# A softmax in two halves of 512 columns, in two of the four attention layers of an eight-layer stack

## The chip, the cores and the metric

The kernel runs on all 8 cores of one Trainium2 chip. Each core takes an eighth of the batch (8 sequences of 64 tokens) and all weights; the cores exchange nothing. The metric is the device time in microseconds (us) of the slowest core, and the median over several executions.

## The reference, cut to what matters

Four attention layers and four expert layers alternate, on a stream x of 64 sequences, 64 tokens and 128 features. The change is in the attention of the first two attention layers, with 16 heads of width 8 and 64 keys per sequence.

```python
# first attention layer (A0 in the kernel)
q = (xn @ q_w + q_b).reshape(B, T, H, dh)
k = (xfn @ k_w + k_b).reshape(B, N, H, dh)
v = (xfn @ v_w + v_b).reshape(B, N, H, dh)
att = jnp.einsum('bthd,bnhd->btnh', q, k) / np.float32(np.sqrt(dh))
w = jax.nn.softmax(att, axis=2)
y = jnp.einsum('btnh,bnhd->bthd', w, v).reshape(B, T, D)
# second one (A1): the same with a clip before the softmax, and a projection
attn = jnp.clip(attn, -CLAMP, CLAMP)
attn = jax.nn.softmax(attn, axis=-1)
x = jnp.einsum('bhqk,bhkd->bqhd', attn, v).reshape(B, Nq, Cq)
return x @ Wo + bo
# around each layer
x = x + jnp.tanh(g_xattn[1]) * _L1_xattn_ref(_layernorm(x, axis=-1), ctx_768, ...)
```

## The kernel before, in words

A core's 512 tokens are 4 tiles of 128 rows. They are worked on in two groups of two tiles (g is 0 or 1). The phases are A0, F0, A1, F1, A2, F2, A3, F3: A is attention, F an expert layer. A group goes through the phases in order, and while one group is in attention the other is in the experts: A1 of group 0 stands beside F0 of group 1, A1 of group 1 beside F1 of group 0. A0 of group 0 has no experts beside it, and A0 of group 1 has the first chunks of F0 of group 0.

Every engine has one queue, in which instructions run in the order in which they were written. That order is fixed when the program is built: each part of a phase is a generator that yields a planned moment (`START[p, g]` plus an offset) before each of its steps, and `in_turn` always lets the generator with the earliest moment write next. A moment only sets the place in the queue. On the chip, an instruction waits for its semaphores, and what is behind it on its engine waits too.

One tile of the attention of A0 and A1 (names and lines in `small_tensor`, `small_scalar`, `small_vector`) goes like this. TensorE makes the scores of 16 heads by 64 keys in two PSUM banks of 512 columns (L612, L711). VectorE takes the maximum over the keys of each head (`highest`, L833; in A1 also a clamp, L836), and subtracts it (`shift`, L845 in A0, L842 in A1); the scores of the next tile use the same banks, so they wait for this shift. ScalarE takes the exponentials (`probs`, L785), TensorE turns them in 8 transposes (`turned`, L719), ScalarE copies them from PSUM (`turned`, L790), and TensorE multiplies them with the values (`weighted`, L728). VectorE divides by the sums (L850, L852) and adds to the stream (L598).

The experts beside it work by chunks: two matmuls (L1481, L1482), tanh on ScalarE (L1538), two VectorE instructions (L1575, L1582), mostly a product on GpSimd (POOL, L1565), and a matmul down (L1496). The matmul L1481 of a chunk waits for L1582 of the chunk two before. The routing weights are made by small VectorE instructions (L1636 to L1748 and others) and spread over the partitions by L1462, which ScalarE copies at L1528.

Of the kernel before, what the change touches and what calls it, by code (L numbers as in the profile page):

```python
# [17 lines left out]
ALU = mybir.AluOpType  # L18
# [4 lines left out]
P = 128  # L23
# [138 lines left out]
def allocate(nc, ctx, A, out):  # L162
# [37 lines left out]
    K.max_steps = signal("max_steps", {A0: TG, A1: 2 * TG, A2: TG, A3: 2 * TG})  # L200
    K.shift_ready = signal("shift_ready", per(TG, *ATTENTION))
    K.probs_ready = signal("probs_ready", per(TG, *ATTENTION))
    K.pT_psum = signal("pT_psum", per(TG, *ATTENTION))
    K.pT_ready = signal("pT_ready", per(TG, *ATTENTION))
# [493 lines left out]
def small_tensor(nc, pe, K, p, g):  # L698
# [3 lines left out]
    def scores(i):  # L702
        pe.wait_ge(K.kbd_ready.sem, K.kbd_ready.value(p, g, i + 1))
        if i:
            pe.wait_ge(K.shift_ready.sem, K.shift_ready.value(p, g, i))
# [51 lines left out]
    yield at + 5.9  # L757
    turned(0)
# [3 lines left out]
    weighted(0)  # L762
    yield at + 8.1
    turned(1)
# [14 lines left out]
def small_scalar(nc, act, K, p, g):  # L779
# [39 lines left out]
def small_vector(nc, dve, K, p, g):  # L819
    V, at = K.v[p], START[p, g]  # L820
    per_tile = K.max_steps.counts[p] // TG

    def scores_of(i):
        lo, hi = S_SMALL[i]
        return K.ps[:, lo:hi + 1, :].rearrange("p b (h k) -> p (b h) k", k=SEQ)
# [1401 lines left out]
```

## Time and profile before

| | us |
|---|---|
| median of 2 runs | 355.91 |
| the two runs | 355.29 and 356.54 |
| the profiled execution, device time | 355.22 |
| span of its slowest core (core 6) | 353.4 |
| spans of all cores | 350.1 to 353.4 |
| busy in that span: TensorE (PE), VectorE (DVE), ScalarE (ACT), GpSimd (POOL) | 274.2, 215.6, 126.4, 110.1 |

In a timeline row the columns are the start, the duration, engine, line, operation, what it writes and reads, shapes, and how many instructions are merged; square brackets hold the idle time of the engine before it and who ended it. In the chain of waits each row is a start, a duration and what the work that ended last was held by. A matmul in float32 is shown as two instructions. The attention of A0 runs at about 22 to 44 us (group 0) and 46 to 70 us (group 1), that of A1 at about 114 to 140 us and 154 to 178 us.

### The profile page before, as it was taken

How to read it: one execution, taken by the hardware profiler on the slowest of the kernel's cores; microseconds unless marked ns; L12 is line 12 of the kernel's file. 1: busy time of each engine (PE TensorE's matmuls, PEld its weight loads, DVE VectorE, ACT ScalarE, POOL GpSimd, SP SyncE). 2: the span in 40 equal slices, each digit the busy share in tenths (PEclk: the TensorE clock that was granted, in tenths of full speed). 3: DMA queues.
4: the chain of work that ended last, by engine and by line, in shares of the span. 5: the costliest groups of instructions: out<-in, count | busy, mean ns of one | idle time of the engine just before them, and what ended most of it. 6: DMA issues, size and time to landing. Idle time of an engine off the chain costs nothing.

```text
span 353.4 us, 5134 instructions; the slowest of 8 cores (350.1 to 353.4 us)
## 1 busy us (share of the span) xinstructions
PE 274.2 (78%) x1830; PEld 200.8 (57%) x1830; DVE 215.6 (61%) x672; ACT 126.4 (36%) x288; POOL 110.1 (31%) x160
## 2 busy tenths in 40 slices
PE   0436767899996999889997899699957987675653
PEld 0223425666684678657875689477734763463353
DVE  7218347833579664888588865756555664775264
ACT  0321512444443463235422543144324523541431
POOL 0345020040455523723341531453023413212110
PEclk9999955989999999899999999989987998885768
DMA  7979100000000000070000000000000000000000
GB/s 151 321 249 336 44 0 2 0 2 2 0 2 1 0 2 0 2 287 33 2 0 2 0 3 2 1 1 2 2 1 0 2 0 0 0 3 15 0 0 15
DMA packets 4072, 13.10 MB, mean 37 GB/s; under 512 B 1200, under 2 KB 2064, under 8 KB 3664
## 3 DMA queue, kind: packets, MB, share of 16 engines
q1 hardware_dynamic: 4048, 12.78, 11.3%
q8 instruction: 14, 0.23, 0.3%
q14 instruction: 10, 0.08, 0.1%
HBM read 12.52 MB, written 0.26 MB: 36 GB/s over the span
## 4 chain that ended last, share of the span: by engine, by line
PE 45%; issue 22%; DVE 15%; POOL 11%; ACT 6%; POOLq 0%; DVEq 0%; ACTq 0%
PE ps L1481 7%; PE ps L1482 6%; PE ps L1496 5%; POOL attn L688 4%; PE ps L711 3%; PE ps L1462 3%; POOL work L1565 3%; PE ps L612 2%; PE ps L719 2%; PE ps L728 1%; DVE raw L1927 1%; POOL attention_rstd L552 1%; POOL raw L552 1%; DVE work L1575 1%; PE ps L897 1%
## 5 line engine op out<-in xcount | busy, mean ns | idle before, releaser
L1565 POOL TENSOR_TENSOR work<-work 128x256 f32<-128x256 f32 x64 | 46.9, 744 | 86.0 <-DVE work L1582 56.4
L1575 DVE SCALAR_TENSOR_TENSOR work<-work,ps 128x256 f32<-128x256 f32 x88 | 36.7, 417 | 47.3 <-ACT work L1538 47.0
L1496 PE MATMUL ps<-work,raw 128*128 128x256 f32 x176 | 52.9, 392 | 3.5 <-POOL work L1565 3.0
L1538 ACT ACTIVATE work<-ps 128x256 f32<-128x256 f32 x88 | 33.6, 384 | 54.5 <-PE ps L1482 54.3
L1481 PE MATMUL ps<-yT_expert,raw 128*128 128x256 f32 x144 | 46.8, 408 | 4.4 <-DVE work L1582 4.3
L1482 PE MATMUL ps<-yT_expert,raw 128*128 128x256 f32 x144 | 45.0, 396 | 0.0
L1582 DVE SCALAR_TENSOR_TENSOR work<-work,ps 128x256 f32<-128x256 f32 x88 | 36.8, 418 | 2.5
L1496 PEld LDWEIGHTS ps<-work,raw 128*128 128x128 f32 x176 | 30.7, 193 | 8.5 <-POOL work L1565 4.0
L1481 PEld LDWEIGHTS ps<-yT_expert,raw 128*128 128x128 f32 x144 | 25.1, 198 | 12.5 <-DVE work L1582 7.6
L1482 PEld LDWEIGHTS ps<-yT_expert,raw 128*128 128x128 f32 x144 | 28.8, 200 | 4.3
L1528 ACT ACTIVATE work<-ps 128x512 f32<-128x512 f32 x32 | 19.1, 598 | 19.8 <-PE ps L1462 19.7
L552 POOL TENSOR_TENSOR expert_rstd<-expert_rstd,minus_half 128x2 f32<-128x2 f32 x10 | 7.0, 704 | 43.5 <-DVE expert_rstd L531 42.8
L688 POOL TENSOR_TENSOR attn<-kT,diag 128x512 f32<-128x512 f32 x16 | 17.2, 1101 | 8.6 <-ACT kT L665 5.6
L1559 POOL TENSOR_TENSOR work<-yT_expert,work 128x256 f32<-128x256 f32 x16 | 11.5, 730 | 14.5 <-PE ps L1482 11.1
L552 POOL TENSOR_TENSOR raw<-raw,minus_half 128x4 f32<-128x4 f32 (+1 forms) x6 | 5.5, 920 | 31.2 <-DVE raw L1975 19.9
L833 DVE TENSOR_REDUCE attn<-ps 128x16 f32<-128x1024 f32 x8 | 9.8, 1222 | 8.0 <-PE ps L711 7.9
L552 POOL TENSOR_TENSOR attention_rstd<-attention_rstd,minus_half 128x2 f32<-128x2 f32 x8 | 5.6, 700 | 26.1 <-DVE attention_rstd L531 26.1
L1854 PE MATMUL ps<-ident,raw 128*128 128x128 f32 x32 | 7.1, 356 | 8.2 <-DVE raw L1927 7.0
L577 PE MATMUL ps<-ident,attention_yt 128*128 128x128 f32 x16 | 4.0, 340 | 10.9 <-DVE attention_yt L535 10.9
L535 DVE TENSOR_SCALAR attention_yt<-X,attention_mv,attention_rstd 128x128 f32<-128x128 f32 x16 | 4.8, 342 | 12.4 <-POOL attention_rstd L552 12.3
L711 PE MATMUL ps<-attn 64*64 64x512 f32 x64 | 12.3, 849 | 0.0
L1895 ACT ACTIVATE raw<-ps,cols 128x256 f32<-128x256 f32 x16 | 8.3, 562 | 9.8 <-PE ps L1854 9.8
(247 smaller groups left out, 522.4 us busy)
## 6 DMA issues: line engine op xcount, KB each, us to landing
raw<-in_experts SPq DMA_DIRECT2D x3, 1152.0 KB, 23.1
raw<-in_experts SPq DMA_DIRECT2D x4, 768.0 KB, 10.4
raw<-in_experts SPq DMA_DIRECT2D x2, 960.0 KB, 11.2
w_x<-in_w_x SPq DMA_DIRECT2D x1, 896.0 KB, 16.5
w_c<-in_w_c SPq DMA_DIRECT2D x1, 576.0 KB, 8.0
raw<-in_experts_up SPq DMA_DIRECT2D x1, 512.0 KB, 8.5
raw<-in_experts_down SPq DMA_DIRECT2D x1, 512.0 KB, 9.4
rows<-in_rows SPq DMA_DIRECT2D x1, 408.0 KB, 5.7
```

What stands on the lines that cost most here:

```text
L552: pool.tensor_tensor(out, source, K.minus_half[:, 0:source.shape[1]], ALU.pow).then_inc(ready, 1)
L688: last = pool.tensor_tensor(V.kbd[i][:, y, :, :], K.kT[p][:, t, y, :].unsqueeze(1).to_broadcast([P, HP, SEQ]), K.diag[:, :].unsqueeze(2).t ...
L711: last = mm(bank[banks[x]][half(y), :], V.q[half(x), i * P + y * SEQ:i * P + (y + 1) * SEQ], kbd[half(x), y, :], start=True, stop=True)
L1481: mm(bank[:, 0:GC], weight(K, p, j, 0), moving, start=True, stop=True)
L1482: mm(bank[:, GC:2 * GC], weight(K, p, j, 1), moving, start=True, stop=True).then_inc(K.gu_psum.sem, 1)
L1496: nc.tensor.matmul(d_bank[:, 0:GC], weight(K, p, j, 2), V.prod[chunk_number(p, g, j) % PRODS], start=j == 0, stop=j == J - 1).then_inc(K.d ...
L1528: act.activation(V.c[:, 2 * k:2 * k + 2, :], K.bank[R_BANK].rearrange("p (r q) -> p r q", r=2), ACT.Copy)\
L1538: act.activation(V.th[n % 2], K.bank[n % 2][:, 0:GC], ACT.Tanh, scale=0.5).then_inc(K.th_ready.sem, 1)
L1559: pool.tensor_tensor(V.yc[r % YCS], yT[:, :], V.c[:, r, :], ALU.mult).then_inc(K.yc_made.sem, 1)
L1565: pool.tensor_tensor(prod, prod, V.c[:, r, :], ALU.mult).then_inc(K.hid_made.sem, 1)
L1575: dve.scalar_tensor_tensor(out=V.gate[n % 2], in0=V.th[n % 2], scalar=1.0, in1=bank[:, 0:GC], op0=ALU.add, op1=ALU.mult).then_inc(K.gate_m ...
L1582: dve.scalar_tensor_tensor(out=V.prod[n % PRODS], in0=V.gate[n % 2], scalar=0.5, in1=bank[:, GC:2 * GC], op0=ALU.mult, op1=ALU.mult).then_ ...
```

## The change

In A0 and A1, each of the two heads-of-8 halves (one PSUM bank each) of a tile gets its own maximum, clamp, shift, exponential, group of four transposes and copy. A2 and A3 are as before, and so is every matmul. The semaphores count twice as many steps, and the moments of the steps are new. The scores of the second tile still wait for both shifts of the first, and `weighted` for both copies.

```diff
-    K.max_steps = signal("max_steps", {A0: TG, A1: 2 * TG, A2: TG, A3: 2 * TG})
-    K.shift_ready = signal("shift_ready", per(TG, *ATTENTION))
+    K.max_steps = signal("max_steps", {A0: 2 * TG, A1: 4 * TG, A2: TG, A3: 2 * TG})
+    K.shift_ready = signal("shift_ready", per(TG, A2, A3) | per(2 * TG, A0, A1))
...
     def scores(i):
         if i:
-            pe.wait_ge(K.shift_ready.sem, K.shift_ready.value(p, g, i))
+            pe.wait_ge(K.shift_ready.sem, K.shift_ready.value(p, g, 2 * i))
...
-    def turned(i):
-        pe.wait_ge(K.probs_ready.sem, K.probs_ready.value(p, g, i + 1))
+    def turned(i, x):
+        pe.wait_ge(K.probs_ready.sem, K.probs_ready.value(p, g, 2 * i + x + 1))
         pr = V.probs[i].rearrange("p h k -> p (h k)")
-        for j in range(HP):
-            last = nc.tensor.transpose(bank[PT_SMALL[i][j // 4]][:, (j % 4) * P:(j % 4 + 1) * P],
-                                       pr[:, j * P:(j + 1) * P], K.ident[:, :])
+        for j in range(HP // 2):
+            n = x * HP // 2 + j
+            last = nc.tensor.transpose(bank[PT_SMALL[i][x]][:, j * P:(j + 1) * P], pr[:, n * P:(n + 1) * P],
+                                       K.ident[:, :])
         last.then_inc(K.pT_psum.sem, 1)
...
     def weighted(i):
-        pe.wait_ge(K.pT_ready.sem, K.pT_ready.value(p, g, i + 1))
+        pe.wait_ge(K.pT_ready.sem, K.pT_ready.value(p, g, 2 * i + 2))
...
-    def probs(i):
-        act.wait_ge(K.shift_ready.sem, K.shift_ready.value(p, g, i + 1))
-        act.activation(V.probs[i], V.probs[i], ACT.Exp, scale=DH ** -0.5).then_inc(K.probs_ready.sem, 1)
+    def probs(i, x):
+        act.wait_ge(K.shift_ready.sem, K.shift_ready.value(p, g, 2 * i + x + 1))
+        pr = V.probs[i][:, 8 * x:8 * x + 8, :]
+        act.activation(pr, pr, ACT.Exp, scale=DH ** -0.5).then_inc(K.probs_ready.sem, 1)
...
-    yield at + 3.8
-    highest(0)
-    yield at + 4.4
-    shift(0)
-    yield at + 6.0
-    highest(1)
-    yield at + 6.6
-    shift(1)
+    for i in range(TG):
+        for x in range(2):
+            yield at + 3.6 + 2.2 * i + 0.5 * x
+            highest(i, x)
+            yield at + 3.8 + 2.2 * i + 0.5 * x
+            shift(i, x)
```

The queues move at three places that matter below.

TensorE in A0 of group 0, before: the transposes of the first tile (eight), the keys and values of the next layer (L635, L645), then the weighted sum.

```order
L711 MATMUL ps<-attn 64x512 x4
L719 MATMUL ps<-ident,attn 128x128 x8
L635 MATMUL ps<-ctxT,w_c 128x512
L645 MATMUL ps<-w_c,ctxT 64x64 x16
L728 MATMUL ps<-vd_small,attn 64x18 x16
L719 MATMUL ps<-ident,attn 128x128 x8
L728 MATMUL ps<-vd_small,attn 64x18 x16
```

And after:

```order
L711 MATMUL ps<-attn 64x512 x4
L720 MATMUL ps<-ident,attn 128x128 x4
L635 MATMUL ps<-ctxT,w_c 128x512
L720 MATMUL ps<-ident,attn 128x128 x4
L645 MATMUL ps<-w_c,ctxT 64x64 x16
L729 MATMUL ps<-vd_small,attn 64x18 x16
L720 MATMUL ps<-ident,attn 128x128 x8
L729 MATMUL ps<-vd_small,attn 64x18 x16
```

L635 now stands between the two fours of transposes of the first tile.

ScalarE in A0 of group 1, before: exponentials (L785) and copies (L790) of whole tiles, with the tanh of the expert chunks (L1538) between them.

```order
L785 ACTIVATE attn<-attn 128x1024
L790 ACTIVATE attn<-ps 128x1024
L1538 ACTIVATE work<-ps 128x256
L785 ACTIVATE attn<-attn 128x1024
L1538 ACTIVATE work<-ps 128x256
L790 ACTIVATE attn<-ps 128x1024
L1538 ACTIVATE work<-ps 128x256 x3
```

And after (L791 is the exponential, L796 the copy, L1550 the tanh):

```order
L791 ACTIVATE attn<-attn 128x512 x2
L796 ACTIVATE attn<-ps 128x512 x2
L1550 ACTIVATE work<-ps 128x256
L791 ACTIVATE attn<-attn 128x512 x2
L1550 ACTIVATE work<-ps 128x256
L796 ACTIVATE attn<-ps 128x512 x2
L1550 ACTIVATE work<-ps 128x256 x3
```

The order is the same, with each whole piece replaced by two halves; on TensorE the transposes of a tile have chunk matmuls between them here.

VectorE in A1 of group 1, before: maximum, clamp and shift of the first tile stand together, behind the two instructions of a chunk.

```order
L1575 SCALAR_TENSOR_TENSOR work<-work,ps 128x256
L1582 SCALAR_TENSOR_TENSOR work<-work,ps 128x256
L833 TENSOR_REDUCE attn<-ps 128x16
L836 TENSOR_SCALAR attn<-attn 128x16
L842 SCALAR_TENSOR_TENSOR attn<-ps,attn 128x1024
L1575 SCALAR_TENSOR_TENSOR work<-work,ps 128x256
```

And after (L846, L849 and L856 are maximum, clamp and shift; L1587 and L1594 the chunk's two):

```order
L1587 SCALAR_TENSOR_TENSOR work<-work,ps 128x256
L846 TENSOR_REDUCE attn<-ps 128x8
L849 TENSOR_SCALAR attn<-attn 128x8
L1594 SCALAR_TENSOR_TENSOR work<-work,ps 128x256
L856 SCALAR_TENSOR_TENSOR attn<-ps,attn 128x512
L846 TENSOR_REDUCE attn<-ps 128x8
L849 TENSOR_SCALAR attn<-attn 128x8
L856 SCALAR_TENSOR_TENSOR attn<-ps,attn 128x512
L1587 SCALAR_TENSOR_TENSOR work<-work,ps 128x256
```

The second instruction of the chunk has moved from ahead of the maximum to between the first clamp and the first shift. In A1 of group 0 the chunk's two instructions, which stood between clamp and shift, now stand between the first half and the second.

## Rows read from the trace of the kernel before

**Rows 1.** The page: its first line.

```profile
span 353.4 us, 5134 instructions; the slowest of 8 cores (350.1 to 353.4 us)
```

**Rows 2.** Timeline, A0 of group 0: first shift and what follows it.

```profile
29.73 1.23 DVE L845 TENSOR_TENSOR attn<-ps,attn 128x1024 f32<-128x1024 f32 x1
30.88 2.28 DVE L2061 TENSOR_TENSOR sel_pairs<-ident 128x2048 fp32r<-128x2048 f32 x1
...
31.11 0.56 PE L612 MATMUL ps<-attn 64*128 64x8 f32 x2 [2.70 <-DVE attn L845]
...
37.12 1.36 PE L645 MATMUL ps<-w_c,ctxT 128*64 128x64 f32 x32
...
38.97 1.11 PE L728 MATMUL ps<-vd_small,attn 128*64 128x18 f32 x32 [0.49 <-ACT attn L790]
39.66 1.27 ACT L671 ACTIVATE vd_small<-ps 64x512 f32<-64x512 f32 x2
...
41.15 1.02 ACT L790 ACTIVATE attn<-ps 128x1024 f32<-128x1024 f32 x1 [0.22 <-PE ps L719]
...
42.22 1.11 PE L728 MATMUL ps<-vd_small,attn 128*64 128x18 f32 x32 [1.11 <-ACT attn L790]
```

**Rows 3.** Chain of waits, A0 of group 1.

```profile
55.83 0.56 PE ps L612 x2
...
65.65 1.02 ACT attn L790
...
66.98 0.43 DVE work L1575
```

**Rows 4.** Chain of waits, A1 of group 0.

```profile
122.45 1.23 DVE attn L842
...
123.70 1.06 ACT attn L785
124.75 0.49 ACT work L1528
```

**Rows 5.** Timeline, A1 of group 0: GpSimd and the first clamp.

```profile
121.00 0.73 POOL L1565 TENSOR_TENSOR work<-work 128x256 f32<-128x256 f32 x1 [1.09 <-ACT work L1528]
121.11 0.64 DVE L836 TENSOR_SCALAR attn<-attn 128x16 f32<-128x16 f32 x1
```

**Rows 6.** Timeline, A1 of group 1.

```profile
159.78 1.23 DVE L833 TENSOR_REDUCE attn<-ps 128x16 f32<-128x1024 f32 x1
...
161.04 0.17 DVE L836 TENSOR_SCALAR attn<-attn 128x16 f32<-128x16 f32 x1
...
161.25 1.22 DVE L842 SCALAR_TENSOR_TENSOR attn<-ps,attn 128x1024 f32<-128x1024 f32 x1
...
162.62 0.36 PE L612 MATMUL ps<-attn 64*128 64x8 f32 x2
```

**Rows 7.** Groups by line and shape: whole run, busy us and mean ns.

```profile
L1582 DVE SCALAR_TENSOR_TENSOR work<-work,ps 128x256 f32<-128x256 f32 x88 | 36.8, 418 | 2.5
L1056 DVE TENSOR_REDUCE attn<-ps 128x8 f32<-128x512 f32 x4 | 2.8, 692 | 2.6 <-PE ps L937 2.5
L1060 DVE TENSOR_TENSOR attn<-ps,attn 128x512 f32<-128x512 f32 x4 | 2.7, 687 | 0.1
L1015 ACT ACTIVATE attn<-attn 128x512 f32<-128x512 f32 x4 | 2.5, 631 | 0.5 <-DVE attn L1060 0.5
L1019 ACT ACTIVATE attn<-ps 128x512 f32<-128x512 f32 x4 | 2.4, 598 | 2.7 <-PE ps L945 2.7
```

**Rows 8.** Stretches: busy us by engine, then TensorE's granted clock.

```profile
147.00:150.00 3.00, 3.00 (x8) 2.36 (x7) 2.93 (x8) 0.64 (x3) 2.48 (x3) 0.50 0.04 5
160.00:170.00 10.00, 10.00 (x83) 7.71 (x82) 8.48 (x16) 6.12 (x10) 3.43 (x5) 1.00 0.01 2
```

**Rows 9.** Timeline of TensorE: two gaps, one before a fall of the clock.

```profile
112.22 0.70 PE L1481 MATMUL ps<-yT_expert,raw 128*128 128x256 f32 x2 [1.16 <-DVE work L1582]
...
145.02 0.41 PE L577 MATMUL ps<-ident,expert_yt 128*128 128x128 f32 x2 [1.14 <-DVE expert_yt L535]
```

More of the change, by code:

```diff
@@ L199, in allocate @@
     K.s_psum = signal("s_psum", per(TG, *ATTENTION))
-    K.max_steps = signal("max_steps", {A0: TG, A1: 2 * TG, A2: TG, A3: 2 * TG})
-    K.shift_ready = signal("shift_ready", per(TG, *ATTENTION))
-    K.probs_ready = signal("probs_ready", per(TG, *ATTENTION))
-    K.pT_psum = signal("pT_psum", per(TG, *ATTENTION))
-    K.pT_ready = signal("pT_ready", per(TG, *ATTENTION))
+    K.max_steps = signal("max_steps", {A0: 2 * TG, A1: 4 * TG, A2: TG, A3: 2 * TG})
+    K.shift_ready = signal("shift_ready", per(TG, A2, A3) | per(2 * TG, A0, A1))
+    K.probs_ready = signal("probs_ready", per(TG, A2, A3) | per(2 * TG, A0, A1))
+    K.pT_psum = signal("pT_psum", per(TG, A2, A3) | per(2 * TG, A0, A1))
+    K.pT_ready = signal("pT_ready", per(TG, A2, A3) | per(2 * TG, A0, A1))
     K.av_psum = signal("av_psum", per(TG, *ATTENTION))
@@ L756, in small_tensor @@
     scores(1)
-    yield at + 5.9
-    turned(0)
+    yield at + 5.7
+    turned(0, 0)
+    yield at + 6.1
+    turned(0, 1)
     yield at + 7.2
@@ L762, in small_tensor @@
     weighted(0)
+    yield at + 7.7
+    turned(1, 0)
     yield at + 8.1
-    turned(1)
+    turned(1, 1)
     if p == A1:
@@ L803, in small_scalar @@
         .then_inc(K.q_ready.sem, 1)
-    yield at + 5.0
-    probs(0)
-    yield at + 6.6
-    turned(0)
-    yield at + 7.4
-    probs(1)
+    yield at + 4.6
+    probs(0, 0)
+    yield at + 5.1
+    probs(0, 1)
+    yield at + 6.2
+    turned(0, 0)
+    yield at + 6.6
+    turned(0, 1)
+    yield at + 6.9
+    probs(1, 0)
+    yield at + 7.3
+    probs(1, 1)
+    yield at + 8.2
+    turned(1, 0)
     yield at + 8.6
-    turned(1)
+    turned(1, 1)
     if p == A1:
@@ L820, in small_vector, with scores_of, highest @@
     V, at = K.v[p], START[p, g]
[L821 to L825, printed above, removed]
+    per_half = K.max_steps.counts[p] // TG // 2
+    def scores_of(i, x):
+        return K.bank[S_SMALL[i][x]].rearrange("p (h k) -> p h k", k=SEQ)
     c = CLAMP * DH ** 0.5
-    def highest(i):
-        steps = Steps(K.max_steps, p, g, i * per_tile)
+    def highest(i, x):
+        steps = Steps(K.max_steps, p, g, (2 * i + x) * per_half)
         dve.wait_ge(K.s_psum.sem, K.s_psum.value(p, g, i + 1))
-        mx = V.max[:, i, :]
-        dve.tensor_reduce(mx, scores_of(i), axis=AX.X, op=ALU.max).then_inc(steps.sem, steps.one())
+        mx = V.max[:, i, 8 * x:8 * x + 8]
+        dve.tensor_reduce(mx, scores_of(i, x), axis=AX.X, op=ALU.max).then_inc(steps.sem, steps.one())
         if p == A1:
@@ L836, in highest, with shift @@
             dve.tensor_scalar(mx, mx, c, -c, ALU.min, ALU.max).then_inc(steps.sem, steps.one())
-    def shift(i):
-        dve.wait_ge(K.max_steps.sem, K.max_steps.value(p, g, (i + 1) * per_tile))
-        mxb = V.max[:, i, :].unsqueeze(2).to_broadcast([P, HEADS, SEQ])
+    def shift(i, x):
+        dve.wait_ge(K.max_steps.sem, K.max_steps.value(p, g, (2 * i + x + 1) * per_half))
+        mxb = V.max[:, i, 8 * x:8 * x + 8].unsqueeze(2).to_broadcast([P, HEADS // 2, SEQ])
+        pr = V.probs[i][:, 8 * x:8 * x + 8, :]
         if p == A1:
-            dve.scalar_tensor_tensor(out=V.probs[i], in0=scores_of(i), scalar=-c, in1=mxb, op0=ALU.max,
+            dve.scalar_tensor_tensor(out=pr, in0=scores_of(i, x), scalar=-c, in1=mxb, op0=ALU.max,
                                      op1=ALU.subtract).then_inc(K.shift_ready.sem, 1)
         else:
-            dve.tensor_tensor(V.probs[i], scores_of(i), mxb, ALU.subtract).then_inc(K.shift_ready.sem, 1)
+            dve.tensor_tensor(pr, scores_of(i, x), mxb, ALU.subtract).then_inc(K.shift_ready.sem, 1)
     def outputs(i):
```

8 lines of the change are left out of this document (4 added, 4 removed).

## The prediction

> **What bounds the kernel now.** I read the page first, then the chain of waits and the timeline of the four stretches in which the changed attention runs, the groups by shape for prices, and the busy time by stretch. The span of the slowest core is 353.4 us [rows 1]; the profiled execution took 355.22 us, so 1.8 us lie around the span, and the median of the runs shown is 355.91, 0.7 us above it.
>
> The four stretches are of three kinds, and the reader should see that first. In A0 of group 0 nothing else runs, and the chain goes hand over hand through VectorE, TensorE and ScalarE: the weighted sum waits 0.49 us and then 1.11 us for the whole copy from PSUM [rows 2]. In A0 of group 1 the first chunks and the routing share VectorE, and the chain passes the copy into a tanh and VectorE's work [rows 3]. In A1 TensorE is the bound: from 160 to 170 us it is busy 10.00 of 10.00 us [rows 8]. Attention there only matters where it stops TensorE's queue.
>
> **What a half costs.** A2 has the same operations on 128x512, so their prices need no estimate [rows 7]. A maximum takes 0.692 us against 1.23 for the whole, a shift 0.687 against 1.22 to 1.23 [rows 2, 6]; two of each cost 0.15 to 0.16 us more than one. The exponential takes 0.631 against 1.06 [rows 4], two cost 0.20 more; the copy 0.598 against 1.02 [rows 2], two cost 0.18 more. The four halves before the next scores can start make VectorE about 0.3 us longer per tile; an instruction that does not depend on the one before begins 0.08 us before that ends (L2061 at 30.88, under a shift that ends at 30.96 [rows 2]), and the second maximum is such a one, which leaves 0.25. One that does depend starts 0.03 to 0.04 after (161.04 after 161.01, 161.25 after 161.21 [rows 6]). Matmuls and transposes stay as many. ScalarE gets 0.38 us more per tile, and is busy for 6.12 of 10 us even in the fullest part of A1 [rows 8].
>
> What is won is that a half can start earlier: an exponential before the second shift, transposes before the second exponential, and above all that after the last transpose only 0.60 us of copy is left, not 1.02.
>
> **A0, group 0: 0.3 us less.** The scores of the second tile waited for the whole shift and started at 31.11 [rows 2]; both halves must be done now too, so they start 0.25 later. The exponential was hidden under these scores and stays hidden. L645 ended at 38.48 and the weighted sum waited until 38.97 [rows 2]; now L645 ends at 38.73, the first half's copy is done under L635 and the second half's under L645, and the weighted sum follows at once, 0.2 earlier than before. Behind it come the transposes of the second tile, then the copy, which took 41.15 to 42.17 [rows 2]. The first half of it could run during the second four transposes, but ScalarE has L671 ahead of it, 1.27 us, which ended at 40.93 [rows 2]. L671 stands behind the second exponentials; these get 0.20 longer and the copy ahead of them 0.42 shorter, so it ends at about 40.7, and two halves of 0.60 end at 41.9. The second weighted sum starts at 41.9 instead of 42.22. Bounds: 0.6 less, if L671 is out of the way; 0.25 more, if nothing of the copy is won.
>
> **A0, group 1: 0.1 us more.** The scores of the second tile start 0.23 later than 55.83 [rows 3]. The last copy, which stands in the chain at 65.65 with 1.02 us, shrinks to 0.60, so its tanh could be 0.2 us earlier. But the tanh of chunk 0 now stands behind the second half's copy, whose transposes have two chunk matmuls in front of them. It gets about 0.8 us later, and with it L1575 and L1582 and the small routing instructions behind them on VectorE. When the later tanh is ready, VectorE is no longer idle: L1575, at 66.98 [rows 3], starts about 0.1 later. Bounds: 0.2 less, if the routing work finds gaps; 0.5 more, if both delays add.
>
> **A1, group 0: 0.15 us more.** Before, the first shift was a maximum, a clamp of 0.64, the chunk's two instructions and the shift that ended at 123.68 [rows 4, 5]. Counted from the start of the maximum (1.23 and a step of 0.03 ahead of 121.11, so 119.85) that is 3.83 us. Now the same chunk pair stands between the halves, and the sum is 4 x 0.69 + 2 x 0.17 + 2 x 0.42 = 3.94, with steps of 0.17 and overlaps of 0.16 that cancel: 3.95 us. That stops TensorE by 0.1 to 0.2 us. In return the copy of the routing weights L1528, which stood behind the whole exponential (123.70 with 1.06, then 0.49 in the chain [rows 4]), goes ahead of its second half; TensorE loses only a few hundredths there now, so little comes back. Bounds: 0.1 less, 0.6 more.
>
> The clamp of 0.64 us began 0.11 us after a GpSimd product of 0.73 us and ended 0.02 us after it; the one at 161.04 with no product beside it took 0.17 [rows 5, 6]. Halving doubles the number of these clamps, from 4 to 8. In the halves' place the products run right behind the chunk pair, so one of the two clamps of a tile meets the end of one, at a price between nothing and 0.47 us; I take 0.02, since the products there begin well before the clamp.
> The Trainium skill (SBUF — State Buffer, section "Who interferes with whom") says that a tensor_scalar in its two-port form and a GpSimd instruction exclude each other for a whole instruction. By that rule, with a clamp caught at the start of a product each time, A1 would take up to four times 0.5 us more, not 0.02; the row at 121.11 agrees that it can happen.
>
> **A1, group 1: 0.7 us more.** Here the place in the queue counts. Before, maximum, clamp and shift followed each other from 159.78 to 162.47, and the scores of the second tile started at 162.62, just as TensorE had come to them [rows 6]: no slack. Now L1582 of a chunk (0.42 us [rows 7]) stands behind the first half's clamp, and the halves add their 0.25 and a second clamp of 0.17 with its step. Written out: 0.69 + 0.03 + 0.17, then 0.34 for L1582 (less its overlap), 0.61, 0.61, 0.03 + 0.17 + 0.04 + 0.69 with overlaps taken off, together 3.4 us against 2.69. TensorE's next instruction is the scores; it stands still for 0.7 us, with everything else of F1 behind it. As it is full afterwards [rows 8], this is not made up. L1582 itself ends at about 161.1 instead of 159.7, just before the chunk matmul that needs it. Bounds: nothing, if TensorE comes there later anyway; 1.4, if tanh and L1528, now behind waiting exponentials, also stop it.
>
> **Sum.** -0.3 + 0.1 + 0.15 + 0.7 = 0.65 us more: 355.9 on the profiled execution's scale, and 355.91 + 0.65 = 356.6 on that of the median. From A2 on nothing changes but the moment. I take 356.5. About 2% (7 us) is what a measurement of this kernel tells from no change; the whole of the changed attention chains is not worth that much.
>
> **Rivals.**
> *The copies win.* If the place of the chunk's L1582 costs nothing (TensorE finds its scores ready), and both A0 groups win their last half copy of 0.42 us while losing little at the shift, the sum is about -0.8: 355.1. For it: the waits of 0.49 and 1.11 us are true waits on the path. Against: rows 6 and 8, no slack and a full TensorE.
>
> *A new fall of the clock, on the slow side.* From 147 to 150 us the granted clock is 0.50, the lower level of 1.2 GHz, after TensorE had been idle for 1.14 us before 145.02; after 1.16 us before 112.22 it did not fall [rows 8, 9]. So gaps of this length are at the edge. If the stop of 0.7 us in A1 group 1, or a shift of the routing chain in A0, brings one more fall of about 4 us, in which half of the speed is lost, that is 2 us on top: 358.5. It decides from a gap of about 1.1 us on; 0.7 alone should not do it. The Trainium skill (TensorE: Matmul & The Clock Gate, "What's actually happening") holds that the throttled state is the default and activity lifts it; by that rule a fall costs half of its length as well, and would make 358.5 too.
>
> *It does not do what it says.* The second weighted sum and the next scores wait for both halves as before, so halving may change only the overheads: 0.25 per tile at the shifts and nothing won, 355.91 + 1.0 + 0.45 for the moved L1582 = 357.4.
>
> **How the numbers follow.** The forecast (356.0 to 357.0) 0.50; the copies win 0.22; overheads alone 0.15; a new fall of the clock 0.10; a fall that goes away, by the same rows 2 us less, 0.03. The range leaves out the ends of the last two: 354.8 to 358.6. Over 2% slower would need three falls or more, 0.02; over 2% faster 0.01; within 2% 0.97.
>
> **What would show it.** Halves of 0.69, 0.63 and 0.60 us. In A0 group 0 the second weighted sum starts 11.1 us after the scores of the second tile before, and should now 10.5. In A1 group 1 a wait of TensorE for the shift, about 0.7 us, ahead of the second tile's scores, where there was none. In A1 group 0 a wait of 0.1 to 0.2. The same falls of the granted clock, at nearly the same places. The prediction is wrong if TensorE does not wait in A1, if a clamp half stands at 0.6 us more than once, or if a stretch of 0.50 appears or goes.

## The result: 2.0 us slower, and a profile with the same work and other falls of the clock

| | before | after |
|---|---|---|
| median, us (range, executions) | 355.11 (354.65 to 356.54, 11) | 357.1 (355.96 to 357.76, 12) |
| ratio to before, 95% interval | | 1.0057 [1.0043, 1.0071] |
| span of the slowest core in the profiled execution | 353.4 | 355.4 |

The change makes the kernel 0.6% slower: less than the 2% bound, but the interval leaves out 1. The median of before over 11 executions is 0.8 us under the one that the prediction started from. So the measured difference is +2.0 us where +0.65 was forecast. Medians, here and below, are over all executions of a kernel; the ratios leave out those in which the four cores of one half of the chip ran longer at a lower granted clock, and so are not always the quotient of two medians.

The first view after is the list of cores: span, and mean granted clock of TensorE.

```profile
core 0: 354.6 us, clock 0.909
core 1: 350.7 us, clock 0.890
core 2: 350.7 us, clock 0.901
core 3: 350.9 us, clock 0.901
core 4: 354.1 us, clock 0.909
core 5: 350.7 us, clock 0.901
core 6: 355.4 us, clock 0.907
core 7: 355.2 us, clock 0.907
```

The cores run the same program and exchange nothing, yet four take 350.7 to 350.9 us and four 354.1 to 355.4. Before, five took 350.1 to 350.8 and three 352.9 to 353.4. The metric takes the slowest of eight, so the upper group decides it. The lower group has hardly moved.

Below, a fall is a stretch in which the granted clock of TensorE reads 0.50 (its level of 1.2 GHz) and not 1.00 (2.4 GHz).

**Two pairs of cores.** Each stage begins with the first instruction of a layer norm (L535 on VectorE), so its starts cut the run into stages. Core 1 before and core 5 after have falls at the same places (22, 45 or 42, 69, 230, 260, 291, 305, 318, 336 us). The second one starts 3.3 us earlier in after and ends at 59 us in both; in the time that this adds TensorE is idle (3.48 us ahead of L577 on both cores). So their difference is the work, as nearly as two cores can show it. Core 6 is the slowest of both kernels.

| stage, us | core 1 before | core 5 after | difference | core 6 before | core 6 after | difference |
|---|---|---|---|---|---|---|
| up to the norm of A0 g1 | 45.1 | 44.4 | -0.7 | 46.1 | 45.0 | -1.1 |
| A0 g1 to A1 g0 | 67.2 | 67.5 | +0.3 | 68.0 | 66.5 | -1.5 |
| A1 g0 to F1 g0 | 29.3 | 29.3 | 0.0 | 29.3 | 31.9 | +2.6 |
| F1 g0 to A1 g1 | 11.3 | 11.2 | -0.1 | 11.4 | 11.2 | -0.2 |
| A1 g1 to F1 g1 | 26.3 | 27.0 | +0.7 | 26.4 | 27.7 | +1.3 |
| from there to the end | 171.4 | 171.3 | -0.1 | 172.2 | 173.1 | +0.9 |
| sum | 350.6 | 350.7 | +0.1 | 353.4 | 355.4 | +2.0 |

With equal falls the change costs 0.1 us. The other 1.9 us of the slowest core stand, for the most part, where its clock fell at other places. The stretches of core 6 after (time, busy us of TensorE, its weight loads, VectorE, ScalarE and GpSimd, then the granted clock) show them:

```profile
72.00:75.00 3.00, 3.00 (x15) 2.06 (x13) 1.50 (x4) 1.37 (x4) 3.00 (x6) 1.00 0.00 0
112.00:118.00 6.00, 5.78 (x16) 4.34 (x16) 2.48 (x7) 2.39 (x5) 2.69 (x4) 0.50 0.00 0
147.00:150.00 3.00, 2.65 (x13) 1.81 (x11) 2.93 (x8) 1.15 (x4) 2.42 (x3) 1.00 0.04 8
153.00:156.00 3.00, 3.00 (x9) 1.90 (x8) 2.79 (x13) 0.38 (x1) 1.39 (x2) 0.50 0.99 254
197.00:200.00 3.00, 3.00 (x9) 2.29 (x9) 2.40 (x6) 0.98 (x2) 1.99 (x3) 0.51 0.01 3
319.00:323.00 4.00, 1.78 (x21) 1.22 (x22) 3.34 (x15) 1.35 (x4) 0.73 (x1) 1.00 0.06 16
```

And the same core before, but for 147 to 150 us, which is in [rows 8]:

```profile
72.00:75.00 3.00, 3.00 (x10) 2.46 (x9) 0.84 (x2) 1.32 (x3) 1.97 (x3) 0.50 0.00 0
112.00:118.00 6.00, 4.20 (x21) 3.31 (x22) 4.69 (x18) 2.36 (x6) 2.59 (x4) 1.00 0.00 0
197.00:200.00 3.00, 3.00 (x15) 2.35 (x14) 2.78 (x7) 1.78 (x4) 3.00 (x4) 1.00 0.00 0
319.00:323.00 4.00, 2.79 (x15) 1.80 (x14) 1.39 (x6) 0.94 (x3) 0.00 (x0) 0.50 0.11 33
```

Two falls (at 72 and 147 us) are gone, three (at 112, 153 and 197) are new, and the one at 112 is twice as long as any that went. The last row shows a further difference: the fall from 317 to 331 us before is one from 323 to 333 after, 3 us shorter. In the last line of the table the fall at 197 adds 1.6 us in its stage, and the shorter one takes 0.6 off.

**The four stages in the timeline of core 6 after.** First A0 of group 0, in the columns of [rows 2]:

```profile
31.37 0.56 PE L612 MATMUL ps<-attn 64*128 64x8 f32 x2 [2.96 <-DVE attn L859]
...
37.05 1.15 PE L645 MATMUL ps<-w_c,ctxT 128*64 128x64 f32 x32
37.22 0.59 ACT L796 ACTIVATE attn<-ps 128x512 f32<-128x512 f32 x1
37.70 1.15 ACT L791 ACTIVATE attn<-attn 128x512 f32<-128x512 f32 x2
38.03 1.06 PE L729 MATMUL ps<-vd_small,attn 128*64 128x18 f32 x32
38.74 1.27 ACT L671 ACTIVATE vd_small<-ps 64x512 f32<-64x512 f32 x2
...
40.04 1.09 ACT L796 ACTIVATE attn<-ps 128x512 f32<-128x512 f32 x2
...
41.17 1.11 PE L729 MATMUL ps<-vd_small,attn 128*64 128x18 f32 x32 [1.06 <-ACT attn L796]
```

The scores of the second tile start 0.26 us later than before, the first weighted sum 0.94 earlier and with no wait, the second 1.05 earlier. Note that two copies in a row take 1.09 us and two exponentials 1.15, not 1.20 and 1.26.

A1 of group 0, VectorE's first tile and the instruction of TensorE that waits for it:

```profile
119.88 0.69 DVE L846 TENSOR_REDUCE attn<-ps 128x8 f32<-128x512 f32 x1 [3.17 <-PE ps L711]
...
122.36 0.73 POOL L1577 TENSOR_TENSOR work<-work 128x256 f32<-128x256 f32 x1 [0.61 <-DVE work L1594]
122.75 0.60 ACT L1540 ACTIVATE work<-ps 128x512 f32<-128x512 f32 x1
122.92 0.20 DVE L849 TENSOR_SCALAR attn<-attn 128x8 f32<-128x8 f32 x1
123.15 0.69 DVE L856 SCALAR_TENSOR_TENSOR attn<-ps,attn 128x512 f32<-128x512 f32 x1
...
123.99 0.36 PE L612 MATMUL ps<-attn 64*128 64x8 f32 x2
...
125.30 0.51 PE L1474 MATMUL ps<-cwT,sel_pairs 128*128 128x256 f32 x2
```

From the start of the maximum to the end of the last shift of the tile it is 3.96 us.

A1 of group 1, to be held against [rows 6]:

```profile
160.20 0.69 DVE L846 TENSOR_REDUCE attn<-ps 128x8 f32<-128x512 f32 x1 [0.53 <-PE ps L711]
...
160.93 0.17 DVE L849 TENSOR_SCALAR attn<-attn 128x8 f32<-128x8 f32 x1
161.00 0.42 DVE L1594 SCALAR_TENSOR_TENSOR work<-work,ps 128x256 f32<-128x256 f32 x1
...
161.34 0.68 DVE L856 SCALAR_TENSOR_TENSOR attn<-ps,attn 128x512 f32<-128x512 f32 x1
...
161.94 0.68 DVE L846 TENSOR_REDUCE attn<-ps 128x8 f32<-128x512 f32 x1
...
162.86 0.69 DVE L856 SCALAR_TENSOR_TENSOR attn<-ps,attn 128x512 f32<-128x512 f32 x1
...
163.70 0.36 PE L612 MATMUL ps<-attn 64*128 64x8 f32 x2 [0.65 <-DVE attn L856]
```

Before, the scores at L612 had no wait; now TensorE stands still for 0.65 us ahead of them, until the second shift ends. From the maximum to that end it is 3.35 us, before 2.69.

The groups by shape, as in [rows 7], give the prices of the halves:

```profile
L846 DVE TENSOR_REDUCE attn<-ps 128x8 f32<-128x512 f32 x16 | 11.0, 686 | 10.8 <-PE ps L711 10.8
L791 ACT ACTIVATE attn<-attn 128x512 f32<-128x512 f32 x16 | 9.9, 635 | 7.4 <-DVE attn L859 6.2 <-DVE attn L856 1.1
L796 ACT ACTIVATE attn<-ps 128x512 f32<-128x512 f32 x16 | 9.5, 597 | 13.3 <-PE ps L720 13.3
L849 DVE TENSOR_SCALAR attn<-attn 128x8 f32<-128x8 f32 x8 | 1.5, 182 | 0.3
```

### The profile page after: what moved, and what is told of

It reads as the page before. It is cut to its first block, busy times and chain, and to the rows that moved or that the text cites. A ratio compares the mean times of both kernels' runs of the same rounds, so it can differ in the third digit from the quotient of the medians.

```text
span 355.4 us, 5170 instructions; the slowest of 8 cores (350.7 to 355.4 us)
## 1 busy us (share of the span) xinstructions
PE 276.5 (78%) x1830; PEld 201.7 (57%) x1830; DVE 218.0 (61%) x692; ACT 128.0 (36%) x304; POOL 109.1 (31%) x160
## 4 chain that ended last, share of the span: by engine, by line
PE 47%; issue 20%; DVE 17%; POOL 9%; ACT 6%; POOLq 0%; DVEq 0%; ACTq 0%
PE ps L1493 8%; PE ps L1494 7%; PE ps L1508 6%; PE ps L711 3%; PE ps L1474 3%; POOL attn L688 3%; PE ps L612 2%; POOL work L1577 2%; PE ps L720 1%; DVE work L1594 1%; DVE raw L1939 1%; DVE work L1587 1%; POOL raw L552 1%; PE ps L577 1%; POOL attention_rstd L552 1%
## 5 line engine op out<-in xcount | busy, mean ns | idle before, releaser
L1577 POOL TENSOR_TENSOR work<-work 128x256 f32<-128x256 f32 x64 | 45.9, 729 | 90.9 <-DVE work L1594 57.9
L1587 DVE SCALAR_TENSOR_TENSOR work<-work,ps 128x256 f32<-128x256 f32 x88 | 36.7, 417 | 44.2 <-ACT work L1550 43.7
L1508 PE MATMUL ps<-work,raw 128*128 128x256 f32 x176 | 52.1, 387 | 3.5 <-POOL work L1577 3.1
L1550 ACT ACTIVATE work<-ps 128x256 f32<-128x256 f32 x88 | 33.7, 383 | 55.6 <-PE ps L1494 55.6
L1493 PE MATMUL ps<-yT_expert,raw 128*128 128x256 f32 x144 | 48.0, 417 | 4.5 <-DVE work L1594 4.4
L1494 PE MATMUL ps<-yT_expert,raw 128*128 128x256 f32 x144 | 45.8, 402 | 0.0
L1594 DVE SCALAR_TENSOR_TENSOR work<-work,ps 128x256 f32<-128x256 f32 x88 | 36.8, 419 | 2.5
L1508 PEld LDWEIGHTS ps<-work,raw 128*128 128x128 f32 x176 | 30.2, 190 | 8.2 <-POOL work L1577 4.0
L1494 PEld LDWEIGHTS ps<-yT_expert,raw 128*128 128x128 f32 x144 | 29.4, 204 | 4.6
L1540 ACT ACTIVATE work<-ps 128x512 f32<-128x512 f32 x32 | 19.1, 598 | 20.6 <-PE ps L1474 20.5
L846 DVE TENSOR_REDUCE attn<-ps 128x8 f32<-128x512 f32 x16 | 11.0, 686 | 10.8 <-PE ps L711 10.8
L796 ACT ACTIVATE attn<-ps 128x512 f32<-128x512 f32 x16 | 9.5, 597 | 13.3 <-PE ps L720 13.3
L791 ACT ACTIVATE attn<-attn 128x512 f32<-128x512 f32 x16 | 9.9, 635 | 7.4 <-DVE attn L859 6.2
L577 PE MATMUL ps<-ident,attention_yt 128*128 128x128 f32 x16 | 4.3, 358 | 10.7 <-DVE attention_yt L535 10.7
L535 DVE TENSOR_SCALAR attention_yt<-X,attention_mv,attention_rstd 128x128 f32<-128x128 f32 x16 | 4.8, 343 | 12.4 <-POOL attention_rstd L552 12.4
## 6 DMA issues: line engine op xcount, KB each, us to landing
raw<-in_experts_down SPq DMA_DIRECT2D x1, 512.0 KB, 11.2
```

What stands on the lines that cost most here:

```text
L846: dve.tensor_reduce(mx, scores_of(i, x), axis=AX.X, op=ALU.max).then_inc(steps.sem, steps.one())
L1493: mm(bank[:, 0:GC], weight(K, p, j, 0), moving, start=True, stop=True)
L1494: mm(bank[:, GC:2 * GC], weight(K, p, j, 1), moving, start=True, stop=True).then_inc(K.gu_psum.sem, 1)
L1508: nc.tensor.matmul(d_bank[:, 0:GC], weight(K, p, j, 2), V.prod[chunk_number(p, g, j) % PRODS], start=j == 0, stop=j == J - 1).then_inc(K.d ...
L1540: act.activation(V.c[:, 2 * k:2 * k + 2, :], K.bank[R_BANK].rearrange("p (r q) -> p r q", r=2), ACT.Copy)\
L1550: act.activation(V.th[n % 2], K.bank[n % 2][:, 0:GC], ACT.Tanh, scale=0.5).then_inc(K.th_ready.sem, 1)
```

## The experiments

The theory from these profiles: the change costs about 0.1 us of work, and the rest of the 2.0 us is a different set of clock falls on the cores that end last. The rival: the cost is at a place of the change, above all the moved L1594 in A1, and would vanish with it. The kernels below give ratios to before, with 95% intervals, and each stage time is read at the norms as above.

**One layer at a time.** Halves in A0 only, and in A1 only; the other layer has the functions of before.

```diff
-            *(small_vector(nc, dve, K, p, g) for p in (A0, A1) for g in G)
+            *((small_vector_halves if p in SPLIT else small_vector)(nc, dve, K, p, g) for p in (A0, A1) for g in G)
...
+SPLIT = (A0,)     # in the second kernel: (A1,)
```

> Halves in A0 only, A1 as before. Spans are in two groups: cores at 350.1 to 350.8 us before and 350.7 to 350.9 after (short), cores at 353 us before and 354 to 355.4 after (long). Theory 'clock': on the short cores the change did minus 0.8 (A0 group 0), plus 0.3 (A0 group 1), 0 (A1 group 0), plus 0.7 (A1 group 1); so here the short cores end at 350.1 (0.5 less than before), while the long cores still have a fall of TensorE's clock at about 111 us in place of the one at 72 us, and end at 354 or more: the time is 355.5 to 356.5, slower than before although less work stands in the path. Rival 'A1's VectorE queue costs all of it': 354.6, faster than before.

> Halves in A1 only, A0 as before. Theory 'clock': everything up to 114 us is as before, with the fall at 72 us, so the only cost is the stop of TensorE in A1 group 1, 0.7 us: short cores 351.3, time 355.8 to 356.0, no fall at 111 us. Rival 'A1's VectorE queue': all of the 2 us, 357.1.

Measured: A0 alone 355.33 us, 1.0004 [0.9991, 1.0016]; A1 alone 354.84 us, 0.9991 [0.9976, 1.0005]. Neither is slower than before, so their two costs don't add up to the 2.0 us of both. Both times are also under what the clock theory had expected (355.5 to 356.5, and 355.8 to 356.0). A1 alone has the full 0.7 us more in A1 of group 1 (27.0 to 27.1 us on all its cores, before 26.3 to 26.4) and still is no slower: the rival, by which that stop sets the time, does not stand. A0 alone has the gain of A0 of group 0 and gives it back: five of its eight cores have a fall at 112 us, which takes 2.7 us where it lasts 7 and 1.2 to 1.4 where it lasts 3 to 4.

**The place of the chunk's instruction.** After, with the maximum, clamp and shift of both halves of the first tile together in A1, as the whole ones stood in group 1 before; and then the same in group 1 alone.

```diff
+            if p == A1 and i == 0:              # second kernel: and g == 1
+                yield at + 3.8
+            else:
+                yield at + 3.6 + 2.2 * i + 0.5 * x
             highest(i, x)
-            yield at + 3.8 + 2.2 * i + 0.5 * x
+            if not (p == A1 and i == 0):        # second kernel: and g == 1
+                yield at + 3.8 + 2.2 * i + 0.5 * x
             shift(i, x)
```

> The changed kernel, but in A1 the four steps of the first tile's maxima and shifts stand together in VectorE's queue, with the chunk's instruction (0.42 us) ahead of them in group 1 and the chunk's pair (0.84 us) behind them in group 0. Theory 'queue': TensorE's stop in A1 group 1 falls from 0.7 to 0.3 us and in group 0 the second tile's scores start up to 0.7 us earlier; short cores 0.4 less than in the changed kernel (350.3). Theory 'clock': the long cores still show falls at 111 or 152 us, and the time stays above 356. Rival: the time falls to 355.1 or below.

> After, with maximum, clamp and shift of both halves of the first tile standing together in A1 of group 1 alone (as before's whole ones did); A1 of group 0 keeps after's order. If the place of the chunk's second VectorE instruction makes the longer stretch of A1 of group 1, that stretch (from its attention norm to the next expert norm) takes 26.6 to 26.8 us instead of 27.0, and A1 of group 0 stays at 29.2 where no fall of the clock stands in it (30.2 when both were changed). Path alone would give 0.35 us less than after: 356.7, ratio to before about 1.0045. If the falls decide, the median can lie anywhere from 354.5 to 357.5 whatever the stretch gives.

Measured: both groups 357.17 us, 1.0057 [1.004, 1.0073]. A1 of group 1 takes 26.75 us, 0.3 less than after. A1 of group 0 takes 30.2, 1.0 more and not less as expected, since the chunk's pair now stands behind all halves, and TensorE waits for it. Core 0 of that kernel (its lines of the experts are 4 higher than after's):

```profile
121.83 0.69 DVE L856 SCALAR_TENSOR_TENSOR attn<-ps,attn 128x512 f32<-128x512 f32 x1
122.44 0.41 DVE L1591 SCALAR_TENSOR_TENSOR work<-work,ps 128x256 f32<-128x256 f32 x1
122.88 0.42 DVE L1598 SCALAR_TENSOR_TENSOR work<-work,ps 128x256 f32<-128x256 f32 x1
...
123.36 0.70 PE L1497 MATMUL ps<-yT_expert,raw 128*128 128x256 f32 x2 [0.80 <-DVE work L1598]
```

Group 1 alone: 358.63 us, 1.0107 [1.0094, 1.012]. The stages came out nearly as expected on the cores without a fall in them (26.8 to 26.9 us in A1 of group 1, 29.2 to 29.3 in A1 of group 0): this kernel has 0.2 us less work in its path than after. And it is 1.5 us slower, above even the 357.5 that was allowed for if the falls decide. That is the clearest run of the study: the sign of the work and the sign of the time differ. Its cores 1, 4 and 5 end at 356.1 to 356.9 us and have two long falls each, 7 us at 111 or 112, and 14 at 265, of which this is the middle (core 5):

```profile
270.00:277.00 7.00, 5.63 (x20) 4.36 (x20) 3.00 (x9) 3.23 (x9) 3.70 (x5) 0.50 0.00 0
```

**Whole shifts, half exponentials.** After, with maximum, clamp and shift as before the change and halves from the exponential on; and the same in A0 alone, with A1 as before.

```diff
-        act.wait_ge(K.shift_ready.sem, K.shift_ready.value(p, g, 2 * i + x + 1))
+        act.wait_ge(K.shift_ready.sem, K.shift_ready.value(p, g, i + 1))
...
+    (small_vector and the counts of max_steps and shift_ready as before)
```

> Maximum, clamp and shift whole as before, halves from the exponential on, in A0 and A1. VectorE's extra 0.25 us per tile, the doubled clamps and the chunk instruction between clamp and shift are gone; the shorter copies remain. Theory 'pieces': short cores gain 0.8 + 0.25 in A0 group 0, lose little in A0 group 1, nothing in A1: 349.6 to 349.9. Theory 'clock': the long cores can still get a fall at 111 us, then the time is 355 to 356 and not 354. Rival 'VectorE's overheads are all of the loss': 354.0, faster than before by 1.1.

> Halves in A0 alone, and there only from the exponential on; maximum and shift are whole, A1 is as before. Cost of the halves at the scores gone (0.25 us per tile), win of the half copies kept: by the path, A0 of group 0 ends 0.9 to 1.1 us earlier than before, group 1 at 0 to +0.3, A1 at 0. So before - 0.8: ratio 0.9977, if the falls of the clock stand where they stood before. The same halves with half shifts gave 1.0004, with halved parts in A1 too (whole shifts) 0.9983. If a fall at 112 us appears on several cores, as it did in after and with the halves in A0 alone, ratio 1.000 or above.

Measured: in both layers 354.48 us, 0.9983 [0.9974, 0.9993]; in A0 alone 354.7 us, 0.9995 [0.9982, 1.0007]. In the first, A1 of group 1 takes 26.6 us and A1 of group 0 29.1 where no fall stands in it. Before, these took 26.4 and 29.3, after 27.0 and 29.2. So the half shifts are most of what costs work, and the half copies win where TensorE waited for them, in A0 of group 0. In both, though, the gain of 1.1 us of A0 of group 0 hardly shows: eight of the 16 profiled cores have a fall of 6 to 7 us at 110 or 111, and one has one of 3. The second kernel should have been 0.8 us faster and is 0.2 faster than the before beside it; the first lies between what the two theories had expected (354.0, and 355 to 356).

**A delay.** One instruction of VectorE that does nothing useful (it writes `sel_ones` once more, 1.2 us) at the head of A0 of group 1, in after and in before.

```diff
     x_ready(dve, K, p, g)
+    if p == A0 and g == 1:
+        ...
+        dve.tensor_tensor(out, high, low, ALU.add)
     for i, t in enumerate(tiles(g)):
```

> The changed kernel with one useless VectorE instruction of 1.2 us (it writes the second table of selectors again) at the head of A0 group 1, on the chain of waits. It undoes the 1.0 us by which the change brought that moment forward, and nothing else. Theory 'clock': the falls of the long cores go back to where they were (72 us, not 112), and the time falls from 357.1 to 355.5 to 356.2, although work was added to the path. Rival 'the pieces cost it': the time rises by 1.1 us to 358.2.

> The kernel before with the useless VectorE instruction of 1.2 us at the head of A0 of group 1, as in the run on the halves, and nothing else. If a delay costs its own length, this gives before + 1.2 us, ratio 1.0034. If what counts is where the clock falls relative to the work behind it, the time is not before + 1.2: cores of one run lie apart by 4 us or more, and the median is before + 2 to + 5, as it was with the halves (+4.1 us against the kernel before, where after alone had +2.0). Third: nothing, if the delay is covered by another wait.

Measured: in after 359.0 us (356.72 to 359.12), 1.0112 [1.0088, 1.0135]; in before 356.9 us, 1.0053 [1.0041, 1.0065]. If after's trouble were its earlier start of A0 of group 1, a delay of about that length would bring before's falls and time back. It did not: the time rose by 1.9 us, as it did in before (by 2.0). Both times of the expectation (355.5 to 356.2, or 358.2) were missed. In the profile the fall at 112 us did go, on seven of eight cores. But so did the one at 72, on seven as well. And that profile is of the fastest of the six executions, 356.72 us; the other five took 358.97 to 359.12, and where the clock fell in them is not known in time, only that cores of one execution lie from 350.6 to 357.4 us. Before with the delay has a core (0) that starts A0 of group 1 at 47.2 instead of 46.1 us and ends at 353.2 as before, and another (5) that ends at 355.1. Core 0 has no fall at 147 us, but that gives it only 0.1 of the 1.1 us back; 0.3 come back in A0 of group 1, and 0.7 behind the norm at 182 us, where a fall of 14 us from 317 on became one of 10 us from 321 on. A delay is not passed on as its length. In after with the delay the rest of the run from the norm at 181 us, where no instruction is changed, takes 169.9 us on core 1 and 173.6 on core 0. The granted clock from 270 to 277 us tells them apart, core 1 first:

```profile
270.00:277.00 7.00, 5.90 (x43) 4.41 (x43) 4.39 (x13) 4.07 (x10) 4.37 (x6) 1.00 0.00 0
```

```profile
270.00:277.00 7.00, 5.68 (x18) 4.90 (x18) 2.79 (x8) 3.24 (x9) 3.19 (x5) 0.50 0.00 0
```

**Fillers.** Seven matmuls of 128x512 whose result nobody reads: three ahead of A0 of group 1, two between its score tiles, two ahead of the first spread of the routing weights. Put into before, after, the one with whole shifts, and the one with whole shifts in A0 alone.

```diff
+def fill_tensor(nc, pe, K, moments):
+    for at, n in moments:
+        yield at
+        for _ in range(n):
+            nc.tensor.matmul(K.bank[D_BANK], K.ident[:, :], K.cT[A1][:, :], start=True, stop=True)
...
+            fill_tensor(nc, pe, K, ((START[A0, 1] + 1.7, 3), (START[A0, 1] + 3.5, 2),
+                                    (spread_at(F0, 0, 0) - 0.01, 2))),
```

> The kernel before, with 7 matmuls of 128x512 whose result nobody reads, in three waits of TensorE: 3 before A0 group 1, 2 between the scores of its two tiles, 2 before the first spread of the routing weights. Theory 'clock': no stretch of low clock from 44 to 76 us; TensorE's work there was twice as slow, so the kernel is 4 to 6 us faster, 349 to 351, on all cores. Rival: the fillers stand in the way and the low clock costs little: 355 or above.

> The same fillers in the changed kernel. Theory 'clock': with the falls of 44 to 76 us gone in both, the change costs its path alone, +0.2 to +0.6 us against e6, unless a later fall moves. Rival 'pieces': 2 us more than e6.

> The same fillers in e4 (maximum and shift whole, halves from the exponential on). If e4's gain of 0.5 us against before is path, it stands here against e6 too: e6 minus 0.5 to 1.0, and this is the fastest of all.

> The same, with seven useless matmuls of 128x512 in the two gaps of A0 of group 1 and the one ahead of the first spread. The best version so far had them with halves from the exponential on in A0 and A1: 353.02, ratio 0.9941. If A1's halves cost path (0.1 to 0.4 us), this is 0.2 to 0.5 us faster than that: ratio 0.993. If they cost nothing or help, 0.994 to 0.997.

| | us | ratio to before, 95% interval |
|---|---|---|
| before + fillers | 354.51 | 0.9979 [0.996, 0.9998] |
| after + fillers | 353.85 | 0.9968 [0.995, 0.9985] |
| halves from the exponential on + fillers | 353.02 | 0.9941 [0.9919, 0.9963] |
| the same in A0 alone + fillers | 351.47 | 0.9897 [0.9858, 0.9936] |

Against before with fillers, after with fillers is 0.7 us faster, where 0.2 to 0.6 us slower had been expected, and the third kernel 1.5 us faster, where 0.5 to 1.0 had been. With fillers on both sides no cost of the change can be seen: the intervals of the first two overlap, and after's is the lower. Their outer ends leave it at most 0.25%. The longer A1 of group 1 is still there, 27.0 us against 26.4 on cores without a fall in it, so most of the 0.57% is not in the change's own instructions. The fillers work where they stand. These are 48 to 55 and 55 to 61 us of core 1 of the last kernel, at full clock, where core 6 of before has 0.50 in both:

```profile
48.00:55.00 7.00, 6.17 (x36) 3.04 (x37) 4.82 (x16) 1.92 (x5) 0.00 (x0) 1.00 0.01 2
55.00:61.00 6.00, 5.90 (x60) 4.68 (x58) 5.72 (x20) 4.08 (x9) 0.00 (x0) 1.00 0.00 0
```

But before with fillers is 0.2% faster, where 4 to 6 us (1.1 to 1.7%) had been expected. Its cores begin A1 of group 0 at 108.4 to 110.1 us, 3 to 4 us earlier than before's (111.9 to 114.1), and the slowest ends only 1.5 us earlier, at 351.9. Most is lost again behind. On four of its eight cores a fall stands at 109 or 110 us, on three of them 7 us long; this is core 3:

```profile
111.00:116.00 5.00, 4.99 (x15) 3.87 (x15) 2.10 (x5) 2.39 (x5) 1.88 (x3) 0.50 0.00 0
```

The last kernel is faster than both kernels of this study, by 1.0% than before, and by more than was expected (0.993 to 0.997). It is still ruled by its slowest core: in the profiled execution seven cores end at 345.8 to 347.7 us, and core 4, with a fall of 7 us at 109, at 351.0. Its six times are 349.48 to 349.92 three times and 353.02 to 353.67 three times. Whether A1's halves cost anything beside fillers is not settled, as the intervals of the last two overlap.

**The falls, counted.** In the ten profiled kernels without fillers (before, after and eight others) there are 80 traces of a core. 43 have a fall at about 72 us, 27 one at about 112, one has both. Of the 27 not one is in before, in before with the delay, or with halves in A1 alone (24 traces): among kernels without fillers the fall at 112 appears only with the halves in A0. But before with fillers has it as shown, 3 us earlier as the rest is. Of the 32 traces with fillers none has a fall between 66 and 78 us, and 18 have one at 106 to 110. So the later fall is not tied to the halves; it may come where the one at 72 is gone. Where no fall stands in it, the stage A1 g0 to F1 g0 takes 29.2 to 29.4 us in all these kernels but two (29.1 with whole shifts, 30.2 in the one explained above). With a fall of 7 us it takes 2.6 to 2.7 more. The stretch from the norm at 181 us to the end takes 171.3 us (median of 41 traces, 169.9 to 172.2) where the fall at about 262 lasts up to 8 us, and 173.6 (of 15, 171.8 to 174.7) where it lasts 12 to 15, with no fall at 190 to 200 in either.

## Why the prediction was right in its sign and range, and short in its size

It forecast 356.5 us in a range of 354.8 to 358.6, and 357.1 was measured. The place is right partly by luck: its base was 0.8 us high, and from the base of 11 executions the same sum gives 355.8. The sum of +0.65 stands against +0.1 of work and about +1.9 of clock. The 357.1 is just outside the 356.0 to 357.0 that had half of the chance, and nearest to the rival of overheads alone (357.4); but that rival had nothing won in A0 of group 0, where 0.7 to 1.1 us were.

- **Prices of the halves.** Predicted 0.69, 0.63 and 0.60 us; measured 0.686, 0.635 and 0.597. Right.
- **A0, group 0: the term of -0.3 was mis-sized.** It is -0.7 on the pair with equal falls and -1.1 on core 6, beyond its bound of -0.6. The late scores (+0.26) and the vanished wait of 0.49 us came as written. Missed: TensorE's work between the scores and the weighted sum took 6.83 us instead of 7.37 (31.37 to 38.20, before 31.11 to 38.48). In it, eight transposes take 1.83 us, before 1.97, and L645 1.15, before 1.36. A part of this is the clock again: before, core 1 took 1.02 us for the L635 that took core 6 1.92. And ScalarE's pairs were counted as 1.26 and 1.20 where they take 1.15 and 1.09. So L671 came 0.92 us earlier instead of 0.2, and the second weighted sum starts 9.80 us after the second scores, where 10.5 was forecast and 11.11 stood before.
- **A0, group 1: +0.1 predicted, +0.3 measured** on the pair, within its bounds. No run took it apart into its steps.
- **A1, group 0: +0.15 predicted, 0.0 measured.** Its first half is right nearly to the hundredth: 3.96 us from the maximum to the last shift, predicted 3.95, and the next scores start 4.11 us after the maximum starts, before 3.98. What failed is "so little comes back": the copy of the routing weights (L1540, at 122.75) now is done ahead of the second exponential, where it ran at 124.66 before. Its L1474 starts at 125.30, in before the same matmul at 125.29, behind scores that began 0.14 us earlier than here, and after its weight load had waited 0.94 us for that copy. The 0.13 us are given back there in full.
- **A1, group 1: +0.7 predicted, +0.7 measured.** The wait of 0.65 us ahead of L612 is the one foreseen, and the VectorE sum of 3.4 us came out at 3.35. The tight order took 0.2 to 0.3 of it away, which shows its place. But the reasoning ended in "this is not made up", and this holds for the stage only: halves in A1 alone have the 0.7 us and no longer time.
- **The clamps.** None of the eight took 0.6 us; the mean is 0.182. One that began at 122.92 beside a product (122.36 to 123.09) took 0.20 and ended 0.03 us after it. The Trainium skill (SBUF — State Buffer, "Who interferes with whom") has the second of two such instructions wait for the first one's end. The 0.64 us of [rows 5] agree with it. This pair tests it little, since a clamp of 0.17 would have ended at 123.09 without any wait. The two prices differ with how late in the product the clamp comes, and here it came late.
- **The step that failed: "the same falls of the granted clock, at nearly the same places".** The rival of a new fall, at 0.10 and 2 us, named the mechanism that made most of the difference, and named a stop of 0.7 us in A1 or a moved routing chain as what might bring it. By the prediction's own signs it is wrong here, as stretches of 0.50 both appeared and went. The new falls are three, two others went, and the largest stands at 112 us, behind A0's halves and ahead of A1's. Its threshold of about 1.1 us failed too. These are gaps of TensorE in after at the times of [rows 9]; the first stands ahead of the matmul of the layer norm of A1 of group 0, which is another place in the program than the L1481 of [rows 9]:

```profile
112.20 0.66 PE L577 MATMUL ps<-ident,attention_yt 128*128 128x128 f32 x2 [1.31 <-DVE attention_yt L535]
...
144.97 0.41 PE L577 MATMUL ps<-ident,expert_yt 128*128 128x128 f32 x2 [1.14 <-DVE expert_yt L535]
```

And before, the one that corresponds to the first:

```profile
114.88 0.41 PE L577 MATMUL ps<-ident,attention_yt 128*128 128x128 f32 x2 [1.31 <-DVE attention_yt L535]
```

The gap of 1.31 us is the same in both; in after the clock fell within it, at 111.7 us, in before it stays at 1.00. The gap of 1.14 us before 145 is the same as before, to the hundredth, and there the clock fell at 147; now it stays at 1.00. One gap does not tell whether a fall follows. Also mis-sized was its price: a fall was said to cost half its length, and 7 us of it cost 2.6. The Trainium skill (TensorE: Matmul & The Clock Gate, "What's actually happening") has half of the full rate in the throttled state. The stretch from 112 to 118 us agrees, with its 0.50. Why the path loses less than half of the fall's length no run took apart. TensorE was busy for 5.78 us in that stretch and for 4.20 at full clock before, so some of the loss may have gone into what had been idle time.

**What is shown and what is open.** Shown: with falls at the same places the work of one pair of cores differs by 0.1 us; with fillers in both kernels no difference can be seen; a kernel with less work in its path is 1.5 us slower; a delay of 1.2 us costs about 2.0 us in either kernel. Only argued: that the earlier A0 of group 0 is what moves the fall from 72 to 112 us. The delay was meant to test it, and in its one profile, of an untypical execution, both are gone; and before with fillers has the later fall without an earlier A0 of group 0. Why cores of one execution follow different sets of falls is open as well.

## What to carry to other kernels

Read the list of cores before any other view, and compare the work on two cores whose clock fell at the same places. In a kernel with many falls, a saving or a stop under 1 us says little about the time: it is the slowest of eight cores, each with its own falls, that is measured. Filling TensorE's idle places takes out the falls that stood there, not those behind: it gave 0.2% alone and 1.0% with the half exponentials in A0, and the cores of the filled kernels lie no closer together (344.0 to 351.1 us in one execution). Halving a step pays where the next engine waits for its end (the copy in A0 of group 0), and costs where the follower needs both halves anyway (the shift).

## What the runs showed of the hardware

- Cores with the same program and no exchange end at 350.6 and 357.4 us in one execution (after with the delay); in the profile of after the spans lie in two groups (350.7 to 350.9 and 354.1 to 355.4), not spread evenly.
- Two independent ScalarE instructions in a row overlap by 0.1 us: 1.09 us for two copies of 0.597, 1.15 for two exponentials of 0.635. A pair of halves that follow each other at once thus costs only 0.07 to 0.09 us over the whole one of 1.02 and 1.06, where the prediction had 0.18 and 0.20.
- A fall can begin in a gap of TensorE and stay away at an equal one: 1.31 us ahead of L577 in A1 of group 0 on core 6, with a fall at 111.7 in after, without one before (114.88).
- The column of the granted clock can read 1.00 while matmuls take nearly twice as long: in A0 of group 0 on core 6 before and after, the eight score matmuls of L711 take 1.98 us at 31.6 and 31.86, in A1 1.09, and the column of core 6 reads 1.00 from 22 to 40 us. Other cores show their low stretch there (22 to 35 us). So the duration of a known group is the surer sign.
